# Router reciprocals on GpSimd, and state products and a zero row in another order

## The edit

VectorE forms the norms and denominators after the scan of batch 13, where it did so after that of batch 14, and no longer takes the reciprocal. GpSimd does: from an integer seed it makes four Newton steps of three operations on 128x512 fp32, each waiting for the one before. VectorE waits for the result ahead of the affinities. On TensorE, the y of batch 13 is made behind the state products of batch 15, where it was ahead of them; zero row 1 moves from ahead of `routed(B - 1)` to behind the y of batch 14, and zero row 2 from there to behind the y of batch 15.

```diff
@@ GpSimd, behind its loop over the batches
+            pool.wait_ge(s["den_ok"], 1)
+            link(g.tensor_scalar(rden.bitcast(I32), den.bitcast(I32), -1.0, float(0x7EF31200), ALU.mult, ALU.add))
+            for n in range(4):
+                link(g.tensor_tensor(eq_rows, den, rden, ALU.mult))
+                link(g.tensor_scalar(eq_rows, eq_rows, -1.0, 2.0, ALU.mult, ALU.add))
+                last = g.tensor_tensor(rden, rden, eq_rows, ALU.mult)
+                if n < 3:
+                    link(last)
+            last.then_inc(s["rden_ok"], 1)
@@ TensorE
                 states_in(b)
                 if b == 0:
                     constants()
+                if b == B - 1:
+                    states_out(B - 3)
                 if b > 0:
                     routed(b - 1)
-                    if b < B - 1:
+                    if b < B - 2:
                         states_out(b - 1)
...
             zero_row(0)
-            zero_row(1)
             routed(B - 1)
...
             states_out(B - 2)
-            zero_row(2)
+            zero_row(1)
...
             states_out(B - 1)
+            zero_row(2)
             zero_row(3)
             zero_row(4)
             tokens_of(0)
@@ VectorE
             def denominators():
                 link(v.tensor_tensor(te(den), bt_(xnorm), be_(wnorm[:, :]), ALU.mult))
-                link(v.tensor_scalar(den, den, 1e-9, None, ALU.add))
-                weight_scales(SUMS.index(B - 2))
-                link(v.reciprocal(rden, den))
+                v.tensor_scalar(den, den, 1e-9, None, ALU.add).then_inc(s["den_ok"], 1)
...
                 states(b)
                 if b - 1 in SUMS and b < B - 1:
                     weight_scales(SUMS.index(b - 1))
+                if b == 13:
+                    norms()
+                    denominators()
                 if b - 1 in HIGHS and HIGHS.index(b - 1) < 10:
                     low_part(HIGHS.index(b - 1), raw_at(HIGHS.index(b - 1)))
...
                 if b == 14:
-                    norms()
-                    denominators()
-
+                    weight_scales(SUMS.index(B - 2))
+
+            dve.wait_ge(s["rden_ok"], 1)
             dve.wait_ge(s["num_ok"], B)
             v.tensor_tensor(aff, ps_num[:, 0:TE], rden, ALU.mult).then_inc(s["aff_ok"], 1)
```

More of the change, by code:

```diff
@@ L234, in moe_ssm_kernel @@
             "low_ok", "dve_chain", "r_pool", "bmax_ok", "bmax_out", "bmax_in", "bmax_used", "scales_ok",
-            "xnorm_ok", "xroot_ok", "gelu_ok", "aff_ok", "affsum_ok", "rows_t", "aff_t", "rows_ok", "oh_ok", "counts_ok", "exp_ok", "counts_used", "tiles_ok", "sig_ok", "cap_ok", "h_act_ok",
+            "xnorm_ok", "xroot_ok", "den_ok", "rden_ok", "gelu_ok", "aff_ok", "affsum_ok", "rows_t", "aff_t", "rows_ok", "oh_ok", "counts_ok", "exp_ok", "counts_used", "tiles_ok", "sig_ok", "cap_ok", "h_act_ok",
             "search", "key_hi_ok", "hi_found", "key_lo_ok", "lo_found", "places_ok", "plane_used", "idx_ok",
```

## The computation

```
xn  = layernorm(x)                       # x: 16 x 512 x 256
h   = scan(lam, xn @ B_w.T)              # linear state recurrence, 64 states
y   = h @ C_w.T + D * xn
num = xn @ waff.T                        # 8 experts
aff = num / (|xn| * |waff| + 1e-9)       # the router
cap = clip(floor(512 * sigmoid(mean(aff) - threshold)), 4, 512)
keep token t for expert e = argmax(aff[t]) if aff[t, e] is among the cap largest of e in its batch row
out = x + y + sum_e( gelu((xn * keep_e) @ W1_e + b1_e) @ W2_e + b2_e )
```

## Where the time went without the edit

| | us |
|---|---|
| median of 3 runs | 624.22 |
| lowest, highest | 624.05, 627.39 |
| profiled execution, its own time | 626.37 |
| profiled execution, span | 624.6 |
| TensorE busy | 577.1 (92% of the span) |
| VectorE busy | 425.9 (68%) |
| ScalarE busy | 432.8 (69%) |
| GpSimd busy | 438.7 (70%) |

### One profiled run, no edit

How to read it: one execution, slowest core, us unless ns; L and a number is a source line. 1 busy time by engine, 2 the same in 40 slices (tenths; PEclk the granted TensorE clock), 3 DMA queues, 4 the chain that set the end, 5 groups by cost and what they waited for, 6 DMA issues and landing times.

```text
span 624.6 us, 16610 instructions
## 1 busy us (share of the span) xinstructions
PE 577.1 (92%) x4661; PEld 496.5 (79%) x4662; DVE 425.9 (68%) x840; ACT 432.8 (69%) x783; POOL 438.7 (70%) x621
## 2 busy tenths in 40 slices
PE   2998878987989999999999999999999999999992
PEld 1675655665879998898898989889898988989882
DVE  5799998888978988866555645555564555556454
ACT  4887769846879967876767576676757666675750
POOL 2897886701166625887887888888888888888855
PEclk9997987989899999999999999999999999999997
DMA  8994776637310315412222211122212212111110
GB/s 303 414 403 145 274 265 198 225 129 258 136 52 19 120 35 178 134 56 63 68 84 76 74 58 53 58 74 67 62 52 60 69 44 71 59 55 34 56 43 30
DMA packets 33588, 72.63 MB, mean 116 GB/s; under 512 B 6519, under 2 KB 19088, under 8 KB 33552
## 3 DMA queue, kind: packets, MB, share of 16 engines
q1 hardware_dynamic: 21488, 46.67, 20.8%
q0 software_dynamic: 11232, 25.20, 13.2%
q10 hardware_dynamic: 832, 0.31, 0.2%
HBM read 50.64 MB, written 27.00 MB: 124 GB/s over the span
## 4 chain that ended last, share of the span: by engine, by line
PE 72%; ACT 7%; DVE 7%; issue 5%; DMA 3%; SPq 3%; POOL 2%; ACTq 0%; DVEq 0%; POOLq 0%
PE ps_bu L929 10%; PE ps_bu L931 10%; PE ps_bu L930 10%; PE ps_t L900 5%; PE ps_t L902 5%; PE ps_t L901 5%; PE ps_y L900 5%; PE ps_y L902 5%; PE ps_y L901 5%; DMA xn_rows<-area 3%; ACT work L646 3%; SPq L286 2%; PE ps_y L768 2%; PE ps_bu L752 1%; PE ps_g L882 1%
## 5 line engine op out<-in xcount | busy, mean ns | idle before, releaser
L1376 DVE SCALAR_TENSOR_TENSOR ring<-ring,h_scale 128x512 f16<-128x512 f32 x156 | 116.1, 752 | 138.3 <-ACT ring L694 137.5
L929 PE MATMUL ps_bu<-area,ring 128*128 x616 | 167.9, 273 | 0.4 <-issue 0.4
L930 PE MATMUL ps_bu<-area,ring 128*128 x616 | 167.9, 273 | 0.0
L931 PE MATMUL ps_bu<-area,ring 128*128 x616 | 167.9, 273 | 0.0
L694 ACT ACTIVATE ring<-ring,bwt 128x512 f16<-128x512 f32 x144 | 103.9, 722 | 27.5 <-ACT ring L686 27.5
L501 POOL DMA_INDIRECT out<-ring,idx_b x74 | 94.5, 1278 | 17.2 <-issue 12.4
L463 POOL DMA_INDIRECT work<-xn_rows,idx_x x70 | 86.0, 1228 | 24.8 <-issue 24.2
L686 ACT ACTIVATE ring<-ps_t,b1t,inv_in 128x256 f32<-128x256 f32 x156 | 78.6, 556 | 31.8 <-PE ps_t L902 26.4
L511 POOL DMA_INDIRECT work<-base_rows,idx_b x74 | 79.5, 1074 | 17.0 <-issue 15.6
L900 PE MATMUL ps_t<-work,area 128*128 128x256 f16 x312 | 85.1, 273 | 1.9 <-ACT work L595 1.8
L900 PE MATMUL ps_y<-work,area 128*128 128x256 f16 x312 | 85.0, 273 | 0.0
(11 more groups left out here) (296 smaller groups left out, 1076.1 us busy)
## 6 DMA issues: line engine op xcount, KB each, us to landing
ring<-L_ffn_W SPq DMA_DIRECT2D x14, 1024.0 KB, 6.3
xn_rows<-area SPq DMA_DIRECT2D x8, 1024.0 KB, 8.9
base_rows<-area SPq DMA_DIRECT2D x8, 1024.0 KB, 7.0
area<-L_attn_u SPq DMA_DIRECT2D x7, 1024.0 KB, 18.0
work<-L_ffn_W SPq DMA_DIRECT2D x3, 1024.0 KB, 5.7
area<-L_ffn_W SPq DMA_DIRECT2D x3, 1024.0 KB, 5.6
work<-base_rows,idx_b POOLq DMA_INDIRECT x74
out<-ring,idx_b POOLq DMA_INDIRECT x74
```

Of the source, the lines that this page charges most:

```text
L929: t.matmul(dst, hh, wh, start=(c == 0), stop=False)
L930: t.matmul(dst, hh, wl, start=False, stop=False)
L931: last = t.matmul(dst, hl, wh, start=False, stop=(c == C - 1))
L1376: v.scalar_tensor_tensor(out=hlo[p][:, cs], in0=h32[:, cs], scalar=h_scale[:, bass.ds(e, 1)], in1=hhi[p][:, cs], op0=ALU.mult, op1=ALU.sub ...
```

## Measured

The kernel now needs 0.84% more time.

The changed kernel takes 630.87 us (median of 13 runs, 627.74 to 633.13) where the kernel before takes 625.38 us (13 runs, 623.82 to 627.57; the first three of them had a median of 624.22 us). The ratio is 1.0084, with a 95% interval of 1.0064 to 1.0103: slower by 4.0 to 6.4 us, about 5.2 us (0.84% of 625.38).

The account below looks back on a forecast made before the run. The expert phase keeps TensorE busy to the end, so its start, set by the affinities, bounds the time. Affinities 2.6 us late plus 0.2 us behind them lose about 2.8 us: 627.0 us predicted, range 622.5 to 630.5 us.

Parts of the forecast that it names:

- the three outcomes: Chances given for the whole kernel's time: faster by over 0.5% 0.07, within 0.5% 0.51, slower by over 0.5% 0.42.
- The main cause: Ahead of the affinities: the reciprocals, moved to GpSimd, become the new bound, ready at 141.0 us at best.
- The length of the chain: GpSimd's reciprocal steps: some 14.6 us undisturbed, plus 4 us for two weight splits and two additions of y.
- The numerators: TensorE's last input to the affinities, batch 15: there at about 138 us, 4.4 us earlier.
- Zero row 2: TensorE, between affinities and token places: costs 3.5 us, partly regained from less idling; 0.2 us added to the loss.
- The affinities then start near 145 us, 2.6 us late: Start of VectorE's affinities, after GpSimd's reciprocals with 4 us added for interference; VectorE and TensorE idle before them.
- The base: VectorE's start on the affinities in the kernel before, taken as 142.44 us, after waiting 0.74 us for TensorE.
- The start of GpSimd's steps: GpSimd starts near 126.4 us, after VectorE's norms and denominators, about 2.7 us long from 123.73 us.

## Review

### Why the prediction came out too low

The forecast was 627.0 us, within 622.5 to 630.5 us and a loss of 2.8 us; measured were 630.87 us and a loss of about 5.2 us (ratio 1.0084, 1.0064 to 1.0103). The sum led to a loss, and that direction held; the size did not, and the likeliest of the three outcomes by the chances given, a change within 0.5% (0.51), was not the one that came. Of the 3.9 us by which the time lay above the forecast, 1.2 us come from the base: over 13 runs the kernel before has a median of 625.38 us, and the forecast was added to the 624.22 us of three.

**The main cause was named.** The affinities need two inputs, the numerators from TensorE and the reciprocals. The forecast said that the reciprocals on GpSimd become the wait that ends last, and they did: the loss comes from the affinities' wait for GpSimd's serial chain of 18.7 us, which stands in place of a reciprocal of 3.3 us on VectorE. In the changed kernel VectorE waits 8.7 us for GpSimd's last product, and the numerators are there 8 us before it. With the reciprocal put back on VectorE, and everything else left as changed, the kernel took 624.61 us against 624.53 us before (ratio 0.9986, 0.9964 to 1.0008): the loss was gone. With two of the four Newton steps taken out, the ratio to the kernel before fell from 1.0084 to 0.9980, 6.5 us for 6.8 us of work.

**The length of the chain held.** I gave GpSimd's steps 14.6 us, and 4 us more for two of VectorE's weight splits and two additions of y that fall into them. They took 18.7 us: 14.2 us undisturbed, and 4.5 us from two scalar steps beside the splits (2.64 and 3.07 us in place of 0.62 us); errors of 0.4 and 0.5 us cancelled, which is luck. The additions cost nothing: products beside them kept 1.26 and 1.27 us. The price had been read from two groups of four GpSimd products, 4.84 us beside a split and 2.79 us "elsewhere". The second group overlapped a split too, by 0.7 us, and there the split had waited (2.88 us in place of 2.33 us).

**The numerators held.** The forecast had the last numerators at about 138 us, 4.4 us earlier than before, by moving the rows of the first profile forward. They came at 138.8 us in one profile of the changed kernel and at 136.6 us in another, 3.6 and 3.1 us earlier than in the first and second profile of the kernel before.

**Zero row 2 held, as a small term.** The forecast added 0.2 us for this row, which now stands ahead of the token places, since TensorE would idle less there, and it did: in the first profiles its waits between the affinities and the last token places fell from 3.97 to 0.50 us, against a row of about 3.5 us. From the affinities to the first expert tile the kernel took 40.80 and 40.90 us in two profiles, the kernel before 40.46 and 40.78 us; with the reciprocal back on VectorE and the new order of TensorE it was 40.45 us. With TensorE's order of before and GpSimd's steps kept, the kernel still took 628.81 us (ratio 1.0071, 1.0039 to 1.0103).

**The term that was mis-sized: "The affinities then start near 145 us, 2.6 us late".** They were 4.35 us late between the first profiles of the two kernels (146.79 against 142.44 us) and 4.87 us between the second ones (144.65 against 139.78 us). Two errors are in the 2.6 us: the time that was subtracted, and the start of GpSimd's steps.

- The base. The 142.44 us came from a profiled execution of 626.37 us, 2 us over the median of 624.22 us, in which TensorE ran the state products of batch 15 at a granted clock of 0.69 over that stretch, in 3.39 us. A second profile of the same kernel, of an execution of 624.04 us, has these products in 1.88 us and the affinities at 139.78 us, 2.66 us earlier. Of these, 1.45 us were there already where the forecast let VectorE begin the norms (123.73 against 122.28 us), so they stood on both sides of the subtraction. The other 1.2 us stood on one side only and made the loss look too small.
- The start of GpSimd's steps. The forecast had it at 126.4 us, 2.7 us behind 123.73 us. It was 128.09 us in the first profile of the changed kernel, and these 1.7 us are the miss between the first profiles. In the second it was 125.93 us, 0.95 us later than the same sum gives from the second profile of the kernel before (122.28 + 2.7 = 124.98 us). In the kernels with three and two Newton steps, which run the same code up to there, it was 125.20 and 125.47 us, so it differs from one execution to the next; why it was late in the changed kernel's profiles stays open.

Between the second profiles the 1.2 and 0.95 us, with 0.1 us of the chain, make up the miss of 2.3 us. That 145 us lies between the two measured starts, 144.65 and 146.79 us, is therefore partly luck. I should have set the profiled execution's time beside the median, and looked for stretches at the lower clock, before taking a point in time from it. The changed kernel's two profiles were of executions over their median too (632.75 and 631.91 us against 630.87 us).

**A term that was left out: the clock in the first expert tile.** In both profiles of the changed kernel TensorE's granted clock fell to 0.50, the lower of its two levels, in the first tile of the expert phase; the stretch up to VectorE's input split of the third tile was 1.67 and 2.87 us longer. Neither profile of the kernel before shows this. It is not shown that the change causes it: the fall also appeared in the profile with the reciprocal back on VectorE, and in none of those with three steps, two steps, or TensorE's order of before. It belongs to the spans of 630.9 and 630.1 us; how often it happens in the timed runs stays open. Of the 13 timed runs of the changed kernel the two with the highest mean clock, 0.970, took 627.74 and 628.59 us, and the two with the lowest, 0.955 and 0.957, took 633.13 and 632.60 us. So part of the 5.2 us may be the clock's, but the fastest run of the changed kernel is still 3.9 us over the fastest of the 13 before (623.82 us).

### What to carry to other kernels

Moving an operation to an idle engine pays only if the slower engine finishes before the other input of the join arrives: here a reciprocal of 3.3 us became a serial chain of 18.7 us, with about 11 us between the denominators and the last numerators. Price the chain beside the instructions it will meet, not by its rows alone. And before a time is read off a profile, set that execution's own time beside the median, look for stretches at the lower clock on the path in question, and ask which part of the delay stands on both sides of the difference.

### What the runs showed of the hardware

- A scalar step of GpSimd on 128x512 (int32 or fp32) that overlapped VectorE's weight split (two inputs in SBUF) took 2.64 us or 3.07 us in place of 0.62 us. These two durations came back in all five profiles with such steps, within 0.01 us. The splits kept their time: 2.32 to 2.35 us, and 2.34 and 2.33 us with the steps taken out. Beside an addition with one input in PSUM the GpSimd products kept their 1.26 us. In the kernel before, a split that overlapped the last of four GpSimd products was the one that waited, and took 2.88 us.
- Executions of one and the same kernel differ by 2 us and more, in part along with TensorE's mean granted clock. With three Newton steps, the six runs with a mean granted clock of 0.970 or 0.973 took 623.82 to 624.98 us, and the four with 0.962 took 626.46 to 626.86 us. The mean does not settle the time by itself: five runs of the changed kernel at 0.965 took 628.0 to 631.23 us.
